# Delta rule: the short convolution takes its input from PSUM, and the sums of squares go to four column tiles

### What is the reference?

```python
def _causal_dw_conv_silu(x, w):          # w has KS = 4 taps for each channel
    y = conv_general_dilated(swapaxes(x, 1, 2), w[:, None, :], window_strides=(1,),
                             padding=[(KS - 1, 0)], feature_group_count=C)
    return silu(swapaxes(y, 1, 2))

def _l2norm(x):
    n = sqrt(sum(x * x, axis=-1, keepdims=True))
    return x / maximum(n, EPS_NORM)

q = _causal_dw_conv_silu(x @ Wq, conv_q).reshape(bsz, seq_len, H, KD)
k = _causal_dw_conv_silu(x @ Wk, conv_k).reshape(bsz, seq_len, H, KD)
v = _causal_dw_conv_silu(x @ Wv, conv_v).reshape(bsz, seq_len, H, VD)
q = _l2norm(q)
k = _l2norm(k)
...                                       # recurrence over the tokens, gate, output projection
```

### What was edited?

The convolution reads the projection where TensorE left it. The copy into `raw`, its three zero columns and the buffer go; a tap that looks j tokens back now writes `acc[j:]` from the first T - j projected tokens. A feature has two PSUM banks of its own (0 and 1, or 2 and 3, in turn), so its projection waits for the convolution of the feature two before. The squares of two features (four halves of 512 tokens) are summed by four matmuls with 32 output columns each, in four column tiles of the array, into four groups of 32 rows of bank 6. The turn of the sums into tokens by heads takes one copy and 4 transposes where it took two copies and 8 transposes; the square root and one VectorE multiplication are split in two because the order of the rows is another.

```diff
-        raw, acc = st.sb("raw", [P, 2, TAPS - 1 + T]), st.sb("acc", [P, 2, T])
+        gated, acc = st.sb("gated", [P, 2, T]), st.sb("acc", [P, 2, T])
...
-        sq_turned = ps[:, 6:8, :].rearrange("p k (t h) -> p (k t) h", h=P)
-        nsq = sq_turned[:, :, 0:2 * DH]
+        sq_turned = ps[:, 7, :].rearrange("p (t h) -> p t h", h=P)
+        nsq = [sq_turned.rearrange("p t (a u k) -> p u t k a", a=2, u=2)[:, u, :, 0:DH, :] for u in range(2)]
...
+        def projected(i):
+            return ps[:, i % 2 * 2:i % 2 * 2 + 2, :].rearrange("p u t -> p (u t)")
...
         # TensorE
-                def norms(i):
-                    for u in range(2):
-                        pe.wait_ge(nt_s, b * (4 * DH) + (done + 2 * i + u + 1))
-                        nc.tensor.matmul(ps[:, 6 + u, :], core.w("pick_head")[:, P - 1 - i:2 * P - 1 - i],
-                                         square[:, (2 * i + u) % 4, :], start=(i == 0), stop=(i == 2 * DH - 1)).then_inc(sq_s, 1)
+                def norms(k):
+                    pe.wait_ge(nt_s, b * (4 * DH) + (done + 4 * k + 4))
+                    for m in range(4):
+                        nc.tensor.matmul(ps[m * 32:(m + 1) * 32, 6, :], core.w("pick_head")[:, P - 1 - k:P - 1 - k + 32],
+                                         square[:, m, :], start=(k == 0), stop=(k == DH - 1),
+                                         tile_position=(0, m * 32)).then_inc(sq_s, 1)
                 for i in range(FEATS):
-                    if i >= 3:
-                        norms(i - 3)
+                    if i >= 4 and i % 2 == 0:
+                        norms(i // 2 - 2)
+                    pe.wait_ge(conv_s, b * (FEATS * 3) + (done + 3 * max(i - 1, 0)))
                     for u in range(2):
-                        pe.wait_ge(rawc_s, b * (FEATS * 2) + (done + 2 * i + u - 1))
-                        nc.tensor.matmul(ps[:, u, :], core.w("L0a_qkv")[:, i * P:(i + 1) * P], core.norm_block(b, u),
+                        nc.tensor.matmul(ps[:, i % 2 * 2 + u, :], core.w("L0a_qkv")[:, i * P:(i + 1) * P], core.norm_block(b, u),
                                          start=True, stop=True).then_inc(proj_s, 1)
...
-                for t in range(QT):
+                for t in range(4):
                     last = nc.tensor.transpose(sq_turned[:, t, :], sq_rows[:, t * P:(t + 1) * P], ident)
...
         # ScalarE
-                    act.wait_ge(conv_s, b * (FEATS * 3) + (done + max(3 * i - 3, 0)))
-                    for u in range(2):
-                        act.wait_ge(wo_s, b * 2 + done)
-                        act.wait_ge(proj_s, b * (FEATS * 2) + (done + 2 * i + u + 1))
-                        nc.scalar.activation(raw[:, i % 2, TAPS - 1 + u * BLK:TAPS - 1 + (u + 1) * BLK], ps[:, u, :],
-                                             ACT.Copy).then_inc(rawc_s, 1)
+                    act.wait_ge(wo_s, b * 2 + done)
                     act.wait_ge(silu_s, b * FEATS + (done + max(i - 1, 0)))
-                    act.wait_ge(rawc_s, b * (FEATS * 2) + (done + 2 * i + 2))
-                    nc.scalar.activation(acc[:, i % 2, :], raw[:, i % 2, 0:T], ACT.Copy, scale=taps[:, i, 0:1]).then_inc(tap0_s, 1)
+                    act.wait_ge(proj_s, b * (FEATS * 2) + (done + 2 * i + 2))
+                    nc.scalar.activation(acc[:, i % 2, :], projected(i), ACT.Copy, scale=taps[:, i, TAPS - 1:TAPS]).then_inc(tap0_s, 1)
...
-                for u in range(2):
-                    act.wait_ge(sq_s, b * (4 * DH) + (done + 4 * DH))
-                    nc.scalar.activation(sq_rows[:, u * BLK:(u + 1) * BLK], ps[:, 6 + u, :], ACT.Copy).then_inc(sqc_s, 1)
-                act.wait_ge(sqt_s, b + (done + 1))
-                nc.scalar.activation(norm[:, :, :], nsq, ACT.Sqrt).then_inc(root_s, 1)
+                act.wait_ge(sq_s, b * (4 * DH) + (done + 4 * DH))
+                nc.scalar.activation(sq_rows, ps[:, 6, :], ACT.Copy).then_inc(sqc_s, 1)
+                act.wait_ge(sqt_s, b + (done + 1))
+                for u in range(2):
+                    nc.scalar.activation(half_of(norm, u), nsq[u], ACT.Sqrt).then_inc(root_s, 1)
...
         # VectorE
-                        nc.vector.scalar_tensor_tensor(out=acc[:, i % 2, :], in0=raw[:, i % 2, j:j + T], scalar=taps[:, i, j:j + 1],
-                                                       in1=acc[:, i % 2, :], op0=ALU.mult, op1=ALU.add).then_inc(conv_s, 1)
+                        nc.vector.scalar_tensor_tensor(out=acc[:, i % 2, j:], in0=projected(i)[:, 0:T - j],
+                                                       scalar=taps[:, i, TAPS - 1 - j:TAPS - j], in1=acc[:, i % 2, j:],
+                                                       op0=ALU.mult, op1=ALU.add).then_inc(conv_s, 1)
...
-                link(nc.vector.tensor_tensor(rnorm[:, :, :], rnorm[:, :, :], nsq, ALU.mult))
+                nc.vector.tensor_tensor(half_of(rnorm, 0), half_of(rnorm, 0), nsq[0], ALU.mult).then_inc(halves_s, 1)
+                link(nc.vector.tensor_tensor(half_of(rnorm, 1), half_of(rnorm, 1), nsq[1], ALU.mult))
```

More of the change, by code:

```diff
@@ L2363, in delta_rule @@
         sm = ps[:, 6:8, :].rearrange("p g (a h v) -> p a g h v", a=4, h=DG)
-        (proj_s, rawc_s, tap0_s, conv_s, silu_s, x_s, ab_s, vt_s, vtc_s, nt_s, sq_s, sqc_s, sqt_s, z_s, exp_s, ln_s, sig_s, root_s,
+        (proj_s, tap0_s, conv_s, silu_s, x_s, ab_s, vt_s, vtc_s, nt_s, sq_s, sqc_s, sqt_s, z_s, exp_s, ln_s, sig_s, root_s,
          rn_s, g_s, vn_s, cum_s, dcay_s, a_s, clear_s, chain_s, gate_s, gsilu_s, gain_s, sqr_s, rms_s, on_s, ott_s, otc_s, wo_s, out_s) = (
             st.sem(n) for n in (
-                "proj", "rawc", "tap0", "conv", "silu", "x", "ab", "vt", "vtc", "nt", "sq", "sqc", "sqt", "z", "exp", "ln", "sig",
+                "proj", "tap0", "conv", "silu", "x", "ab", "vt", "vtc", "nt", "sq", "sqc", "sqt", "z", "exp", "ln", "sig",
                 "root", "rn", "g", "vn", "cum", "dcay", "a", "clear", "chain", "gate", "gsilu", "gain", "sqr", "rms", "on", "ott",
@@ L2370, in delta_rule @@
         ks_s, tr_s, su_s, r_s, u_s, st_s, o_s = (st.sem(n) for n in ("ks", "tr", "su", "r", "u", "st", "o"))
-        r2_s = st.sem("r2")
+        r2_s, halves_s = st.sem("r2"), st.sem("halves")
         def pair(name):
@@ L2384, in delta_rule, with half_of @@
         steps = LEVELS - 1
-        sq_turned = ps[:, 6:8, :].rearrange("p k (t h) -> p (k t) h", h=P)
-        nsq = sq_turned[:, :, 0:2 * DH]
-        sq_rows = o[:, 0:QT // 2, :].rearrange("p t c -> p (t c)")
+        sq_turned = ps[:, 7, :].rearrange("p (t h) -> p t h", h=P)
+        nsq = [sq_turned.rearrange("p t (a u k) -> p u t k a", a=2, u=2)[:, u, :, 0:DH, :] for u in range(2)]
+        def half_of(v, u):
+            return v[:, u * 4:(u + 1) * 4, :].rearrange("p t (k a) -> p t k a", a=2)
+        sq_rows = o[:, 0:QT // 4, :].rearrange("p t c -> p (t c)")
         queries, keys = slice(0, DH), slice(DH, 2 * DH)
-        gates = raw[:, :, TAPS - 1:].rearrange("p k (t c) -> p k t c", c=DH * VD)
+        gates = gated[:, :, :].rearrange("p k (t c) -> p k t c", c=DH * VD)
         done = AHEAD
@@ L2400, in _ @@
         def _(pool):
-            nc.gpsimd.memset(raw[:, :, 0:TAPS - 1], 0.0).then_inc(clear_s, 1)
             nc.gpsimd.memset(eps_col[:, :], 1e-5).then_inc(clear_s, 1)
@@ L2559, in _ @@
                 pe.wait_ge(out_s, b * 2 + done)
-                def norms(i):
-                    for u in range(2):
-                        pe.wait_ge(nt_s, b * (4 * DH) + (done + 2 * i + u + 1))
-                        nc.tensor.matmul(ps[:, 6 + u, :], core.w("pick_head")[:, P - 1 - i:2 * P - 1 - i],
-                                         square[:, (2 * i + u) % 4, :], start=(i == 0), stop=(i == 2 * DH - 1)).then_inc(sq_s, 1)
-                for i in range(FEATS):
-                    if i >= 3:
-                        norms(i - 3)
-                    for u in range(2):
-                        pe.wait_ge(rawc_s, b * (FEATS * 2) + (done + 2 * i + u - 1))
-                        nc.tensor.matmul(ps[:, u, :], core.w("L0a_qkv")[:, i * P:(i + 1) * P], core.norm_block(b, u),
+                def norms(k):
[4 more added lines that the diff above has]
+                                         tile_position=(0, m * 32)).then_inc(sq_s, 1)
+                for i in range(FEATS):
+                    if i >= 4 and i % 2 == 0:
+                        norms(i // 2 - 2)
+                    pe.wait_ge(conv_s, b * (FEATS * 3) + (done + 3 * max(i - 1, 0)))
+                    for u in range(2):
+                        nc.tensor.matmul(ps[:, i % 2 * 2 + u, :], core.w("L0a_qkv")[:, i * P:(i + 1) * P], core.norm_block(b, u),
                                          start=True, stop=True).then_inc(proj_s, 1)
@@ L2595, in _ @@
                     last.then_inc(gate_s, 1)
-                for i in range(FEATS - 3, 2 * DH):
-                    norms(i)
-                pe.wait_ge(sqc_s, b * 2 + (done + 2))
-                for t in range(QT):
+                norms(DH - 1)
```

(13 more changed lines are left out.)

### What did one profiled run look like?

How to read it: one execution, slowest core, us unless ns; L and a number is a source line. 1 busy time by engine, 2 the same in 40 slices (tenths; PEclk the granted TensorE clock), 3 DMA queues, 4 the chain that set the end, 5 groups by cost and what they waited for, 6 DMA issues and landing times. The chain is left out here.

```text
span 5773.9 us, 98069 instructions
## 1 busy us (share of the span) xinstructions
PE 4272.9 (74%) x39193; PEld 2769.3 (48%) x39193; DVE 3154.0 (55%) x4751; ACT 2743.9 (48%) x4218; POOL 1970.4 (34%) x1513
## 2 busy tenths in 40 slices
PE   6897798799689668886665866766666665287668
PEld 3785597488389523334643722322222223165443
DVE  6446644744744357773222257777877775252442
ACT  5223422522422236564324478888878885162112
POOL 3332332432333142200405345555555553450000
PEclk9888888888888779997867987878878886587878
DMA  3000000000000122220111212121212122021000
GB/s 126 2 2 1 1 2 2 1 2 2 0 2 2 50 68 75 73 70 18 46 50 50 76 57 44 23 44 23 44 22 44 22 44 44 30 67 46 0 0 15
DMA packets 154488, 186.56 MB, mean 32 GB/s; under 512 B 79904, under 2 KB 120488, under 8 KB 150600
## 3 DMA queue, kind: packets, MB, share of 16 engines
q1 hardware_dynamic: 142440, 158.13, 10.7%
q0 software_dynamic: 11616, 22.39, 1.2%
HBM read 99.25 MB, written 83.04 MB: 32 GB/s over the span
## 5 line engine op out<-in xcount | busy, mean ns | idle before, releaser
L2172 ACT ACTIVATE strain_soft<-strain_soft,strain_pos 128x1024 f32<-128x1024 f32 x1024 | 1089.2, 1139 | 146.6 <-DVE strain_soft L1990 146.4
L1990 POOL TENSOR_TENSOR strain_soft<-strain_feats 128x1024 f32<-128x1024 f32 x384 | 827.5, 2163 | 651.6 <-PE strain_p_l L2110 637.6
L2110 PE MATMUL strain_p_l<-strain_soft,par_L 128*32 128x512 f32 x4096 | 639.0, 716 | 478.4 <-DVE strain_raw L2203 252.4
L1990 DVE TENSOR_TENSOR strain_soft<-strain_feats,strain_p_f 128x1024 f32<-128x1024 f32 x640 | 753.0, 1213 | 203.7 <-PE strain_p_l L2110 200.8
L2727 ACT ACTIVATE delta_ysb<-delta_ps 128x256 f32<-128x256 f32 (+1 forms) x384 | 146.9, 383 | 709.0 <-PE delta_ps L2514 617.8
L2110 PEld LDWEIGHTS strain_p_l<-strain_soft,par_L 128*32 128x32 f32 x4096 | 96.3, 119 | 794.1 <-ACT strain_soft L2172 399.8
L1433 ACT ACTIVATE heads_probs<-heads_p 128x512 f32<-128x512 f32 (+3 forms) x768 | 335.4, 489 | 297.2 <-PE heads_p L1331 248.8
L2449 POOL TENSOR_TENSOR delta_vT<-delta_vT,par_L0a 128x256 f32<-128x256 f32 x384 | 278.9, 741 | 485.7 <-DVE delta_tt L2808 219.9
L1472 DVE TENSOR_REDUCE heads_tops<-heads_p 128x2 f32<-128x1024 f32 (+3 forms) x384 | 351.4, 953 | 116.1 <-PE heads_p L1354 80.3
L2832 DVE SCALAR_TENSOR_TENSOR delta_acc<-delta_raw,par_L0a,delta_acc 128x1024 f32<-128x1024 f32 x216 | 366.9, 1721 | 26.0 <-ACT delta_acc L2675 20.8
L2425 POOL TENSOR_TENSOR delta_square<-delta_qkT 128x512 f32<-128x512 f32 x128 | 194.9, 1543 | 305.1 <-ACT delta_qkT L2663 305.1
(11 more groups left out here) (533 smaller groups left out, 8876.6 us busy)
## 6 DMA issues: line engine op xcount, KB each, us to landing
strain_band<-bands SPq DMA_DIRECT2D x16, 2048.0 KB, 7.7
heads_ring<-image SPq DMA_DIRECT2D x64, 256.0 KB, 3.9
bands<-strain_weight SPq DMA_DIRECT2D x32, 512.0 KB, 11.2
exp_got<-sent SPq DMA_DIRECT2D x97, 132.0 KB, 2.2
image<-heads_parts SPq DMA_DIRECT2D x48, 256.0 KB, 2.7
sent<-fill SPq DMA_DIRECT2D x26, 396.0 KB, 4.3
results<-heads_taken SPq DMA_DIRECT2D x32, 256.0 KB, 2.0
exp_home<-back SPq DMA_DIRECT2D x16, 512.0 KB, 3.8
```

The source lines that it names most:

```text
L1990: neng.tensor_tensor(soft[:, o % FOLD, :], feats[:, group % 2, order(o) + 1:order(o) + 1 + T], of, ALU.subtract).then_inc(sem, 1)
L2110: last = nc.tensor.matmul(p_l[quarter, m % 2, :], core.w("L2a_out")[:, at:at + 32], soft[:, 2 * pair + par, half * BLK:(half + 1) * BLK], ...
L2172: nc.scalar.activation(soft[:, o % FOLD, :], soft[:, o % FOLD, :], ACT.Gelu, bias=pos[:, order(o):order(o) + 1]).then_inc(gelu_s, 1)
```

### What were the times without the change?

| | |
|---|---|
| median time of 3 runs | 5776.76 us |
| time of the profiled execution | 5775.72 us |
| its span in the profile | 5773.9 us |
| TensorE / VectorE / ScalarE / GpSimd busy over the span | 74% / 55% / 48% / 34% |
| mean granted TensorE clock (share of full speed) | 0.818 |
| 50 to 158 us (features of the first sequence): TensorE, VectorE, ScalarE, GpSimd busy | 75.72, 95.13, 65.89, 49.85 us |
| the same stretch: granted TensorE clock | 0.90 |
| idle time of VectorE before its convolution until the first tap was there, four sequences together | 20.8 us |
| one tap on VectorE, minimum / median / maximum of 216 | 1.271 / 1.943 / 2.150 us |
| ScalarE, median: copy of a half / first tap of a feature | 0.598 / 1.149 us |

### Faster or slower?

Change in run time: -1.6%.

| | before | after |
|---|---|---|
| median | 5776.2 us (4 runs, 5764.89 to 5786.56) | 5678.29 us (4 runs, 5673.77 to 5692.61) |
| profiled execution / its span | 5775.72 / 5773.9 us | 5673.77 / 5671.7 us |
| mean granted TensorE clock | 0.818 | 0.817 |
| features, first projection to the copy of x that follows the last SiLU, four sequences | 397.1 us | 300.0 us |

The ratio of after to before is 0.9835, with a 95% interval of 0.9809 to 0.9861: 98 us less by the medians. (The median of before is over one run more than in the table of before.)

The account below looks back on a forecast made before the run. VectorE's taps were taken to bound the features. Gains of 97 us from taps, 4 from sequence starts and 2 from the norms, less 5 for the ring and clock, make 98 us: 5679 us forecast, range 5655 to 5712.

Parts of the forecast that it names:

- VectorE is the bound in the features: Short convolution: VectorE's three taps set the pace, 216 taps taking 366.9 us with only 20.8 us idle for ScalarE.
- 1.27 us a tap, 97 us less: Convolution taps on VectorE: with the first input in PSUM, each falls from 1.721 to 1.27 us, 97 us over 216.
- 4 us from a shorter start of each sequence: Start of each sequence: two ScalarE copies of 0.6 us leave the path, giving some 4 us.
- 2 to 3 us from the shorter turn of the norms: Turn of the norms: its shorter form gives 2 to 3 us, of which the sum counts 2.
- The ring over two features, at most 7.8 us against 7.6: Features: SiLU, squares, four sums, projection, first tap and handoffs take at most 7.8 us against VectorE's 7.6; just about fits.
- 5 us off for the ring and for a lower clock of the less busy TensorE: Allowance against the gain: 5 us taken off for the two-feature dependency loop and a lower clock of the less busy TensorE.
- The way to the other side, taps still slowed at 1.94 us: Convolution: slowing stays despite PSUM, a feature takes 5.83 us, 36 us more in all, time 5813 us; slower given 0.02.

### Why was the prediction right, and where its terms were off?

The main cause of the 98 us: VectorE's three taps of the short convolution read two tensors from SBUF while GpSimd squared the feature before, from SBUF too, and the two engines held each other up. (A feature is 128 channels by 1024 tokens, 18 for each of four sequences.) With the taps' first input left in PSUM they don't. A tap fell from 1721 to 1280 ns, and 216 x 0.441 = 95.3 us left the path on which VectorE was the bound. Two runs show it from both sides. With the taps put back to SBUF, and the one ScalarE copy that this needs, the kernel took 5781.89 us beside 5766.7 for the kernel before on the same chip. With the squares alone cut to one column in the kernel before (its norms are then not those of the data), and nothing of the change made, it took 5672.73 us.

- **VectorE is the bound in the features.** Right: its idle time ahead of the taps was 26.0 us before and 24.5 after, while its busy time fell by 95.6 us.
- **1.27 us a tap, 97 us less.** Right; 1.28 us and 95.3 us were measured. The evidence was in the trace of before: the last feature, with no squares beside it, ran at 1.28 us a tap, and another layer had a VectorE instruction with one input in PSUM beside a busy GpSimd at 1.21 us.
- **4 us from a shorter start of each sequence.** From the first projection to the first tap on VectorE the four sequences took 17.7 us before and 14.6 after, so about 3 us. Of these, 1.5 us went again: VectorE waited 4.2 us in all, in place of 2.7, for its third and fourth features, whose projections took up to 3.8 us where one of the steady run takes 1.98. In such a stretch of the second sequence (511 to 519 us) the granted clock was 0.57.
- **2 to 3 us from the shorter turn of the norms** (the sums of squares turned into tokens by heads). About right, but not where it was looked for. From the copy of x that follows the last SiLU to the scaled values, the four sequences took 104.5 us together before and 100.6 after. The other traces agree: 103.2 and 103.3 us in the two others with full sums and 8 transposes, 100.2 and 100.3 in the two others with column tiles and 4. In most sequences the two hardly differ: in the first one the copy and the transposes that went gave 0.3 us up to the end of the square root, and the split square root and multiplication took more than half of it back. But the old turn took 26.6 to 27.4 us in 4 of its 12 sequences, with the granted clock at 0.62 to 0.63, and the new one never more than 25.3, though its clock was 0.63 to 0.64 throughout.
- **The ring over two features, at most 7.8 us against 7.6.** The four sums wait for the squares of two features, so SiLU, squares, sums, the next projection and its first tap have to fit into VectorE's time for two features. The judgement (it fits) was right; two terms were mis-sized, and the errors cancelled, which is luck. The four instructions of 1.88 us in the timeline are one projection of two halves, since each of these fp32 matmuls is two instructions (288 for 144 calls). So a projection costs 1.98 us and not 0.95, and the four sums, in column tiles, hold the projection up by 1.00 us and not 1.9. The ring took 7.50 us of 7.66. The 7.8 us weren't an upper bound: with four full sums in sequence, 3.8 us at this price, the ring would be an estimated 1.06 + 2.0 + 3.8 + 1.98 + 1.15 + 0.7 = 10.7 us. It fits because the tiles run side by side.
- **5 us off for the ring and for a lower clock of the less busy TensorE.** In the features the clock didn't fall: 0.93 before and 0.92 after in the first sequence. Behind them it did in part: up to the chunks of the first sequence it was 0.70 and then 0.64, at no cost in time, and in the output projection that ends each sequence it was 0.75, 0.71, 0.60 and 0.57 before and 0.58, 0.60, 0.60 and 0.60 after, and these four stretches took 49.6 and 53.4 us together. Whether the change lowered it there, no run separates.
- **The column tiles.** With full sums back, each feature's by themselves, and the taps in PSUM, the kernel took 5673.86 us, 0.9844 of before, where the kernel after has 0.9835: the tiles carry none of the gain that the times can show; the traces give the 2.7 us ahead of the chunks to the tiles and their shorter turn together. They free 19 to 21 us of TensorE in each sequence's features, an engine on which nothing waits at this pace.
- **The way to the other side, taps still slowed at 1.94 us.** It didn't happen; no tap of after took more than 1.284 us.

The total (5679 us forecast, 5678.29 measured) agrees more closely than its parts do, and more closely than the measurement can tell: the interval of the ratio spans a gain of 80 to 110 us. In the two profiled executions the features gave 97.0 us and the stretches up to the chunks 3.9; the chunks and the output projection, whose code is the same, were 13.4 us longer, and the eight later layers 14.5 us shorter. That the last two cancel is luck. The chunks of one sequence took 334 to 342 us and the later layers 3800 to 3830 us in six traces in which that code doesn't differ. Chunks and output projection of all four sequences took 1402.7 us before and 1416.1 after. In the four other traces they took 1401.9 us (the order of before, squares of one column), 1416.2 (after with taps from SBUF), 1407.4 (after with full sums) and 1404.7 (after with squares of one column). The two kernels with the order of before are the lowest, so the change may cost some us there; with 2.0 us between the two groups at the nearest, that isn't shown. What sets these times in a given execution stays open.

The Trainium skill, page "SBUF — State Buffer", section "SBUF: two separate sides", says that VectorE and GpSimd share one pair of SBUF ports, that a VectorE instruction with two SBUF inputs takes the pair only against a GpSimd one that reads SBUF, and that the pair is "an exclusive lock, not a bandwidth split". The four combinations of taps and squares agree with the condition: 1721 ns a tap from SBUF beside squares of 512 columns, 1284 beside squares of one column, 1280 and 1279 from PSUM. The squares of a single column agree with the blocking: up to 1.19 us where one began inside a tap from SBUF, 0.19 us beside taps from PSUM. The same section says that the lock is held for the whole instruction. An estimate by that is 3 x 1.28 + 2 x 1.04 = 5.92 us a feature; 5.33 us was measured. The rows of one such feature in the kernel before (ns: minimum/median/maximum, first and last start; the four taps include the last one of the feature before):

```profile
L2832 DVE SCALAR_TENSOR_TENSOR delta_acc<-delta_raw,par_L0a,delta_acc x4: 1273/1944/2122, 82.8 to 88.1; 128x1024 f32<-128x1024 f32 x4
L2425 POOL TENSOR_TENSOR delta_square<-delta_qkT x2: 1039/1530/2022, 85.9 to 86.9; 128x512 f32<-128x512 f32 x2
```

One tap kept its 1.27 us, and the two that met squares took 2.12 and 1.94 us. So they lost 0.84 and 0.66 us to squares that take 1.04 us alone: in this kernel part of each square still overlapped a tap, and here the measurement decides.

### What carries over to other kernels?

Look in the trace for one instruction with two durations, and at what the neighbour engine does in the slow one: here VectorE's taps took 1.27 to 1.29 us or 1.94 us and more, and all 128 slow ones had a GpSimd instruction beside them. Where both engines take their tensors from SBUF, an input of VectorE that TensorE has already put in PSUM is worth leaving there; here 1.5 us a feature came back, and the copy was saved besides. And before an instruction row is taken for the price of one operation, count how many instructions the operation makes.

### What did the runs show of the hardware that was not expected?

- GpSimd is held up as VectorE is: a square of 512 columns took 1543 ns on average beside taps from SBUF and 1041 beside taps from PSUM.
- ScalarE writes the first tap of 1024 columns in 1.114 us from PSUM and in 1.149 us from SBUF.
- Eight 128x32 instructions (four sums in four column tiles) took 1.06 us from first to last, though each lasted 0.60 us: the four tiles run side by side. Four full instructions, half as many sums, took 2.12 us with full sums put back.
